# Fifty-eight products whose results are not read, added to the TensorE queue before the first state-space chunk

## What was changed

A function `fill(n)` issues n products on PE: each takes slice 0 of `SEL` as weights (80 x 128, bf16) and slices 0 to 3 of `SEL` as the moving rows (80 x 512, bf16), and writes PSUM bank 0, the bank that the first spread of C overwrites later. They wait for nothing and signal nothing. In all 58 are issued, at five places of the preparation of chunk 0.

```diff
@@ -1192,17 +1192,27 @@
+            def fill(n):
+
+                for _ in range(n):
+                    pe.matmul(c.ps[:, C_BANK[0], :], SEL[:, 0, :], SEL[:, 0:4, :], start=True, stop=True)
+
             mean1(0)
+            fill(4)
             var1(0)
+            fill(10)
             proj(0)
+            fill(2)
             for k in range(2):
                 branch(0, k)
+            fill(14)
             for k in range(2):
                 rank(0, k)
             for k in range(2):
                 step_size(0, k)
             for k in range(2):
                 states(0, k)
+            fill(28)
             for at in range(-1, ALL_UNITS + 3):
```

## What the kernel has to compute

```python
x = _layer_norm(inputs, gamma, beta)
proj = x @ W_proj + b_proj
z = silu(proj)
u1 = softplus(proj @ W_fc + b_fc)
u2 = softplus(proj @ W_bc + b_bc)
# _ssm(u, ...), once for u1 and once for u2:
dbc = u @ W_x + b_x                                # 64 + 16 + 16 columns
delta = softplus(dbc[..., :64] @ W_dt + b_dt)
dA = exp(einsum('bld,dn->bldn', delta, A))
dBu = einsum('bld,bln,bld->bldn', delta, Bmat, u)
h = dA_t * h + dBu_t                               # scan over the positions
y = einsum('bdn,bn->bd', h, C_t)
return y1 * z + y2 * z + skip
```

## The kernel as it stood

| what | us or share |
|---|---|
| time, median of 3 runs (lowest to highest) | 2812.61 (2811.77 to 2814.84) |
| profiled execution: its time, and its span in the trace | 2812.75, 2810.9 |
| mean granted TensorE clock of that execution | 0.958 |
| PE busy | 2580.5 (92%) |
| DVE busy | 2181.7 (78%) |
| ACT busy | 1923.0 (68%) |
| POOL busy | 1609.7 (57%) |
| first product of the chunk-0 preparation starts at | 611.91 |
| first spread of C starts at | 654.13 |

### Its profile

One profiled execution on the slowest core, in us unless ns is written; L12 is line 12 of the kernel. 1 busy time (PEld: TensorE's weight loads), 2 busy tenths in 40 slices (PEclk: granted clock), 3 DMA queues, 4 the chain that ended last, 5 costly groups with the idle time before them and its releaser, 6 DMA issues.

```text
span 2810.9 us, 71698 instructions
## 1 busy us (share of the span) xinstructions
PE 2580.5 (92%) x24589; PEld 1617.6 (58%) x24589; DVE 2181.7 (78%) x4487; ACT 1923.0 (68%) x4985; POOL 1609.7 (57%) x1968
## 2 busy tenths in 40 slices
PE   5889888866887699999999999999999999999998
PEld 2333333322322376777777777777777777777774
DVE  3777787546999688888888888888888888888883
ACT  1466666755665477777777777777777777777775
POOL 0000000006777587777777777777777777777771
PEclk6799999977999899999999999999999999999999
DMA  4000102003433221122222222122212222222211
GB/s 151 1 14 14 27 14 53 18 0 110 130 127 128 71 57 51 51 70 56 57 56 71 61 57 55 50 80 56 55 51 70 56 57 56 71 61 57 54 49 30
DMA packets 175272, 165.30 MB, mean 59 GB/s; under 512 B 42486, under 2 KB 149812, under 8 KB 174788
## 3 DMA queue, kind: packets, MB, share of 16 engines
q1 hardware_dynamic: 174916, 160.72, 20.3%
HBM read 63.03 MB, written 8.65 MB: 26 GB/s over the span
## 4 chain that ended last, share of the span: by engine, by line
PE 58%; ACT 6%; issue 2%; DVE 0%; DMA 0%; SPq 0%; POOL 0%; ACTq 0%; POOLq 0%
PE ps L1852 10%; PE ps L1897 7%; PE ps L1842 7%; PE ps L1873 6%; PE ps L1885 6%; PE ps L1858 6%; PE ps L1865 6%; PE ps L1941 2%; PE ps L1938 2%; PE ps L1881 2%; ACT L2109 1%; ACT lo_GT L2109 1%; PE ps L1919 1%; ACT lo_PR L2050 1%; PE ps L1931 1%
## 5 line engine op out<-in xcount | busy, mean ns | idle before, releaser
L1779 POOL TENSOR_TENSOR lo_TB<-lo_TB,lo_A 128x512 f32<-128x512 f32 x384 | 400.3, 1042 | 263.5 <-ACT lo_A L2075 259.2
L1773 POOL TENSOR_TENSOR lo_TB<-lo_TB,lo_RB 128x512 f32<-128x512 f32 x384 | 488.5, 1272 | 1.0 <-DVE lo_TB L2212 1.0
L616 DVE TENSOR_REDUCE ac_PM<-ps 128x1 f32<-128x512 f32 (+3 forms) x640 | 351.4, 605 | 128.2 <-PE ps L474 71.0
L1852 PE MATMUL ps<-lo_W,lo_XS 128*128 128x512 f32 x768 | 395.9, 597 | 20.0 <-DMA lo_W<-in_L_ffn_Wqkv 12.3
L2068 ACT ACTIVATE lo_PTS<-ps 96x512 f32<-96x512 f32 x384 | 227.9, 593 | 256.3 <-PE ps L1865 253.3
L2050 ACT ACTIVATE lo_PR<-ps,lo_NM 128x96 f32<-128x96 f32 x1536 | 396.7, 353 | 2.3 <-DVE lo_NM L2224 2.3
L1783 POOL TENSOR_TENSOR lo_PR<-lo_PR,lo_RI 128x384 f32<-128x384 f32 x384 | 317.3, 826 | 130.3 <-DVE lo_RI L2189 130.1
L597 ACT ACTIVATE ac_PT<-ps 128x1024 f32<-128x1024 f32 (+1 forms) x320 | 275.6, 896 | 147.7 <-PE ps L501 86.0
L2218 DVE TENSOR_REDUCE lo_SS<-lo_SQ 128x8 f32<-128x512 f32 x384 | 260.7, 679 | 56.0 <-ACT lo_SQ L2063 48.7
L1858 PEld LDWEIGHTS ps<-ident,lo_TB 128*128 128x128 f32 x1536 | 192.4, 142 | 193.2 <-issue 176.4
L1897 PE MATMUL ps<-lo_W,lo_XS 128*128 128x256 f32 x768 | 268.7, 431 | 0.0
(11 more groups left out here) (267 smaller groups left out, 5681.3 us busy)
## 6 DMA issues: line engine op xcount, KB each, us to landing
lo_VB<-lo_VT SPq DMA_DIRECT2D x384, 96.0 KB, 2.2
sm_BS<-b_rows SPq DMA_DIRECT2D x128, 256.0 KB, 3.2
lo_VA<-lo_VT SPq DMA_DIRECT2D x384, 64.0 KB, 1.9
lo_VA<-lo_VT SPq DMA_DIRECT2D x384, 32.0 KB, 1.8
lo_XS<-xa SPq DMA_DIRECT2D x192, 32.0 KB, 1.9
lo_W<-in_L_ffn_Wqkv SPq DMA_DIRECT2D x24, 256.0 KB, 2.9
lo_XS<-xb SPq DMA_DIRECT2D x46, 128.0 KB, 2.3
ac_QS<-q_stack SPq DMA_DIRECT2D x16, 224.0 KB
```

The lines of the kernel that those rows point to most:

```text
L616: dve.tensor_reduce(PM[:, st % 2, j, i, h:h + 1], bank("p1", k)[:, 0:w], AX.X, ALU.max, negate=True).then_inc(s.p1_maxed, 1)
L1773: pool.tensor_tensor(tb, tb, rb, ALU.add).then_inc(s.rotated, 1)
L1779: pool.tensor_tensor(tb, tb, A[:, g, :].unsqueeze(2).to_broadcast([P, 2 * GH, DH]), ALU.mult).then_inc(s.scaled, 1)
L1852: pe.matmul(c.ps[:, QK_B[par], :], XS[:, j % 2, :], W[:, g, 0:2 * GD], start=True, stop=True).then_inc(s.qk_done, 1)
```

## Measured

Run time stayed within half a per cent, down by 0.15%.

The changed kernel took 2810.36 us (median of 20 runs, 2805.18 to 2816.53) against 2814.36 us for the kernel before (20 runs, 2809.97 to 2819.83). The ratio is 0.9985, with a 95% interval of 0.9978 to 0.9992. On 2814.36 us that is 4.2 us less, with 2.3 to 6.2 us as the interval.

A forecast was written before the change was run, and what follows sets the result against it. No engine is full; chunk 0's preparation is one chain through PE, ACT, DVE and POOL, mostly PE at the lower clock. Gains of 1.0, 1.0, half of 2.8 and 1.2 make 4.6 us: 2808.0 us, range 2803.5 to 2813.5 (8 in 10).

The forecast's parts named there:

- within 0.2%: Whole kernel: the case that its time stays within 0.2% of the time before; chance 0.53.
- faster: Whole kernel: the case that it becomes faster by over 0.2%; chance 0.40.
- The projection and the first branch product gain 1.0 us each: Chunk 0's preparation: a raised clock saves 1.0 us on the projection and 1.0 on the first branch product, both counted whole.
- The rank products and the first step-size product gain 2.8 us, as an even bet: Chunk 0's preparation: full clock saves 2.8 us on the rank products with the first step-size product; half was counted.
- narrow products don't hold the clock up: Rank products, ground for doubt: before the change the clock stayed at 0.50 in a busy stretch of narrow products.
- an idle stretch of some 3 us ahead of them: Ahead of the rank products: warm, fourteen fills last 3.1 us in a wait of 5.0, so about 3 us stay idle.
- The first units start slow again: Units behind the preparation: twenty-eight warm fills last 6.2 us of a 10.1 us wait, about 7 idle; probably cold again.
- 1.2 us for the variance product and the units: Variance product in the preparation and the first units behind it: 1.2 us counted together as gain from a raised clock.
- Slow fills that outlast their waits cost up to 4 us: Preparation waits: fills never raise the clock, outlast waits and delay the chain by 4 us, to 2816.6; slower has chance 0.07.

The follow-up runs named there:

- the second execution: The changed kernel profiled once more with no edit; its stretch from the first preparation product to the first spread of C took 38.15 us against 39.29.

## Review

### Why the prediction was right

The forecast was 2808.0 us, 4.6 us less than the 2812.61 us of the first three runs before, with rather more weight on "within 0.2%" than on "faster". Measured were 4.2 us less, so within 0.2% (ratio 0.9985, 0.9978 to 0.9992; medians 2810.36 and, over 20 runs, 2814.36 us). The main cause is the one it named: the added products keep TensorE busy in waits of the first chunk's preparation, the granted clock goes from 0.50 to 1.00, and real products on the chain take half the time. This shortens the preparation from 42.22 us to 39.29 in one execution of the changed kernel and 38.15 in another (0.7 us of the latter is luck: the preparation's first product, ahead of any fill, found the clock still up from the stage before). With each added product cut to one column, in the same place, the preparation took 42.25 us and the kernel 0.9997 of the time before.

Point by point:

- **The projection and the first branch product gain 1.0 us each.** From the projection's start to the first branch copy it took 5.00 us before and 3.10 after. With only the fills of 4 and 10 kept it is 3.10 as well, and with those and the fill of 2 left out 4.99. The term was right where the clock came up in time. In the second execution the ten fills ran slow (4.47 us), the projection too, and 3.92 us remained: half of the term.
- **The rank products and the first step-size product gain 2.8 us, as an even bet.** Where they found full clock, the time from their start to the first step-size copy went from 5.69 us to 3.04, so 2.65: the size was right. The changed kernel missed it in one execution (4.69) and had it in the other (3.04), with the same idle time of 2.79 us in front. With 26 fills in place of 14 that idle time was 0.20 us, and it was had too.
- **Half the reason given for that bet was wrong.** That half was that narrow products don't hold the clock up, read from 11 us of the kernel before at 0.50; the other, an idle stretch of some 3 us ahead of them, was right (2.79). In the first execution of the changed kernel the clock rose towards the end of those same rank products, at about 634.8 us, and it stayed up through all of them with 26 fills ahead. What kept it down before is not shown.
- **The first units start slow again, since 28 fills at full clock end too early.** This came true. The 28 took 6.21 us and ended at 646.45; the clock fell at 648.4, the first spread came at 651.46. The idle stretch was 5.02 us, where about 7 had been worked out. In a pair of executions alike up to that point, taking the 28 away changed neither the preparation (38.14 against 38.15 us) nor the units (268.49 against 268.50).
- **1.2 us for the variance product and the units.** The variance product gained nothing: 2.07 us before, 2.03 and 2.08 in the two executions. The units took 268.5 to 268.7 us in the changed kernel and 269.35 before, 0.7 to 0.85 less. The place was wrong in the main: VectorE waits for a gather early in each of the four chunks, and these four waits came to 5.6 us before and 4.9 after. In the first units, which the term meant, the wait went from 1.23 to 0.95 us; the larger part came in the second chunk (1.40 to 0.67 us), long after the last fill, while the third and fourth waits grew by 0.3 us together. That the fills cause this is not shown.
- **Slow fills that outlast their waits cost up to 4 us.** That happened in one place only: in the second execution the ten slow fills reached into the projection, and from the variance product's start to the projection's it took 6.14 us instead of 5.79. The 0.35 us were less than the clock gave back behind it.
- **No term for the rest of the kernel.** In both executions of the changed kernel the clock fell in the last local layer, which cost 1.6 us; the profiled kernels with no fills, fewer fills or fills of one column don't show it. Whether the fills cause it is open.

So the mechanism was right, and that the sum came so close is partly luck. The rank and step-size products were counted at half of 2.8 us and gave 2.65 in one execution and 1.0 in the other, the projection and the first branch were counted whole and came whole or by half, and the gain of the units came from elsewhere. In one execution the preparation gave 2.9 us and the units 0.7; in the other 4.1 (0.7 of it not from the fills) and 0.85. Less the 1.6 us of the last layer that leaves 2.0 and 3.3 us, against 4.2 us with an interval of 2.3 to 6.2 in the timed runs: the first lies a little outside.

### What to carry to other kernels

Products that compute nothing can pay on a chain that goes to and fro between engines, if they keep TensorE busy until shortly before the next real product on the chain, so that it finds the clock up: judge a fill by the idle time that is left behind it at full clock, not by the wait as the slow trace shows it. The 28, which left 5.02 us idle before the next product, were work for nothing here. Look also for a clock that the real products raise by themselves and that falls while TensorE waits: before the change it stood at full level from about 627.8 to 631.2 us with nothing to run, and with 14 products put there, and none ahead of them, the rank products still found it. And since the step of the clock falls on another product from one execution to the next, measure such a change by stretches inside the trace and by many runs, not by one pair of spans.

### What the runs showed of the hardware

The same instruction stream met the clock in two ways. In one execution it came up at 617.7 us, 5.5 us after the first preparation product, fell at 631.3, and came up again at 634.8. In another it was still up from the stage before as the first product began (1.34 us instead of 2.05), fell near 611 us, came up only at about 621.2 after 10.2 us in which PE had never paused, and then stayed up to about 645. An idle time of 2.79 us ahead of the rank products cost the clock in the one execution and left it in the other. The same pieces of the chain took 3.10 against 3.92 us and 4.69 against 3.04 us for that reason. The Trainium skill, page "TensorE: Matmul & The Clock Gate", section "Part 1: The HAM clock gate", says that the activity monitor's beat runs on its own and doesn't start anew with the kernel, and that the number of slow products varies from run to run for that reason. The two executions agree with it.

A bf16 product of 512 columns in a row costs 0.216 us at full clock: 28 of them took 6.21 us, and one alone 0.39, so 5.82 for 27. At the lower clock ten took 4.47 us and one alone 0.61, so 0.43 each. The Trainium skill, page "TensorE: Matmul & The Clock Gate", section "Part 1: The HAM clock gate", gives 215.7 ns from start to start at full clock and 426.7 ns at the lower one. The trace agrees with both.
